# Attention's weights without GpSimd: the tenth score tile on ScalarE and VectorE, the sum over heads on TensorE

### What does this kernel compute?

```python
qf, kf, vf = ...      # per head: queries, keys, values
scores = jnp.einsum('bntk,bnsk->bnts', qf, kf) / (np.float32(np.sqrt(Hs * Ws)) * temperature)
p_attn = jax.nn.softmax(scores, axis=-1)
av = jnp.einsum('bnts,bnsk->bntk', p_attn, vf)
...
p = _fno_layer(av, Pcw, Psw, H, W)     # its skip part is a sum over heads
```

### What does the change do?

GpSimd's program is removed from the stage. The tenth tile is formed as the other nine are, so that each head has ten ScalarE products and ten VectorE multiply-adds, five in each part. For the sum over heads, ScalarE writes once per head a 128 x 128 diagonal matrix `diag` (the identity times `pv` of the head), and TensorE multiplies the untransposed weights with it in each `turn`, accumulating over all 32 heads in two banks of PSUM that no other operation of the stage uses. After the last head VectorE copies the two banks to `t.at`. The loop has two heads peeled in front and three behind in place of one and four.

```diff
-    scaled, second = free.take(B, N), free.take(B * N)
+    diag = free.take(3, N)
...
-    shared = tiles - 1
-    parts = (range(0, shared // 2), range(shared // 2, shared))
+    parts = (range(0, tiles // 2), range(tiles // 2, tiles))
...
             run(dve, head)
-
-        @block.gpsimd
-        def _(pool):
...
+            dve.wait_ge(s.sc_turned, 2 * HEADS)
+            for b in range(B):
+                dve.tensor_copy(t.at[:, b, :], m.ps[4 + b][:, 0:N])
...
             def scores(n, three, b):
                 pe.wait_ge(s.sc_left, n + 1)
-                pe.wait_ge(s.sc_pool, 3 * n + 3)
...
-            def turn(n, b):
+            def turn(n, three, b):
                 u = 2 * n + b
                 pe.wait_ge(s.sc_probs, u + 1)
                 pe.wait_ge(s.sc_kept, u + 1)
+                pe.wait_ge(s.sc_diag, n + 1)
+                pe.matmul(m.ps[4 + b][:, 0:N], probs[:, b, :], diag[:, three, :], start=(isinstance(n, int) and n == 0),
+                          stop=(isinstance(n, int) and n == HEADS - 1))
                 pe.transpose(m.ps[2 + b][:, 0:N], probs[:, b, :], m.consts["eye"][:, :]).then_inc(s.sc_turned, 1)
...
+            def weight(n, three):
+
+                act.activation(diag[:, three, :], m.consts["eye"][:, :], ACT.Identity, scale=t.pv[:, ds(n, 1)]).then_inc(s.sc_diag, 1)
...
                 if within(n, 2):
                     first_half(n + 2, (three + 2) % 3, 1)
+                    weight(n + 2, (three + 2) % 3)
                 keep(n, 0)
...
             for n in range(2):
                 for part in range(2):
                     first_half(n, n, part)
+                weight(n, n)
             run(act, head)
```

More of the change, by code:

```diff
@@ L1008, in attention_weights @@
     free = Arena(m.X, t.free_start)
-    scaled, second = free.take(B, N), free.take(B * N)
+    diag = free.take(3, N)
     neg, total, inv = q.take(B), q.take(B), q.take(B)
-    shared = tiles - 1
-    parts = (range(0, shared // 2), range(shared // 2, shared))
+    parts = (range(0, tiles // 2), range(tiles // 2, tiles))
     def run(eng, head):
-        head(0, 0)
+        for n in range(2):
+            head(n, n)
         with eng.Fori(0, (HEADS - 5) // 3) as n3:
             for three in range(3):
-                head(3 * n3 + 1 + three, (1 + three) % 3)
-        for n in range(HEADS - 4, HEADS):
+                head(3 * n3 + 2 + three, (2 + three) % 3)
+        for n in range(HEADS - 3, HEADS):
             head(n, n % 3)
@@ L1131, in head @@
                 if within(n, -1):
-                    turn(n - 1, 1)
+                    turn(n - 1, (three + 2) % 3, 1)
                 scores(n, three, 1)
-                turn(n, 0)
+                turn(n, three, 0)
             run(pe, head)
-            turn(HEADS - 1, 1)
+            turn(HEADS - 1, (HEADS - 1) % 3, 1)
         @block.scalar
@@ L1784, in fourier_operator @@
         s = parallel_sems(m, "x1_out affine_in head_in head_step head_done sp_stage sp_u sp_u_sb sp_modes sp_inner sp_outer g_weighted g_sum "
-                          "sc_half sc_left sc_raw sc_dve sc_neg sc_exp sc_probs sc_turned sc_kept sc_pv sc_pool "
+                          "sc_half sc_left sc_raw sc_dve sc_neg sc_exp sc_probs sc_turned sc_kept sc_diag "
                           "sk_norm sk_stage sk_turned sk_sb sk_prod sk_done "
```

### Where does the old version spend its time?

How to read it: one execution, slowest core, us unless ns; L and a number is a source line. 1 busy time by engine, 2 the same in 40 slices (tenths; PEclk the granted TensorE clock), 3 DMA queues, 4 the chain that set the end, 5 groups by cost and what they waited for, 6 DMA issues and landing times. The chain is left out here.

```text
span 2377.7 us, 51544 instructions
## 1 busy us (share of the span) xinstructions
PE 1851.4 (78%) x14100; PEld 1386.1 (58%) x14100; DVE 1671.5 (70%) x4126; ACT 1558.8 (66%) x3843; POOL 595.9 (25%) x653
## 2 busy tenths in 40 slices
PE   3999638677778999999979699000878887689898
PEld 2666427677766999999557477000346633246643
DVE  5777787799966888887445477776568388357446
ACT  2777413377778888887757487764766564576776
POOL 1555241155520000000600000033246421136411
PEclk9999869799999999999989799555999999799999
DMA  4000100300000000000000011432212133222057
GB/s 160 1 0 0 55 0 0 142 1 0 0 1 0 1 0 0 0 0 1 0 1 0 14 66 62 128 97 64 111 75 84 49 124 124 82 88 89 30 181 243
DMA packets 65010, 123.37 MB, mean 52 GB/s; under 512 B 10673, under 2 KB 13745, under 8 KB 63281
## 3 DMA queue, kind: packets, MB, share of 16 engines
q1 hardware_dynamic: 60624, 121.51, 14.7%
q10 hardware_dynamic: 4320, 1.09, 0.2%
HBM read 63.85 MB, written 58.72 MB: 52 GB/s over the span
## 5 line engine op out<-in xcount | busy, mean ns | idle before, releaser
L1369 PE MATMUL bank<-l_pt,X 128*128 128x128 f32 x2176 | 265.7, 275 | 0.0
L1303 DVE SCALAR_TENSOR_TENSOR X<-X 128x256 f32<-128x256 f32 x544 | 227.2, 479 | 45.8 <-ACT X L1332 45.7
L1369 PEld LDWEIGHTS bank<-l_pt,X 128*128 128x128 f32 x2176 | 254.3, 192 | 0.0
L1332 ACT ACTIVATE X<-X 128x256 f32 (+1 forms) x544 | 231.9, 500 | 3.3 <-PEq L1184 3.3
L1482 ACT ACTIVATE l_q<-X,l_pt 128x128 f32 (+1 forms) x384 | 157.2, 482 | 31.9 <-POOL l_q L1736 20.6
L1119 PE MATMUL bank<-X,l_q 128*128 128x128 f32 x1280 | 158.3, 280 | 12.6 <-DVE l_q L1040 10.5
L1119 PEld LDWEIGHTS bank<-X,l_q 128*128 128x128 f32 x1280 | 149.7, 194 | 15.4 <-DVE l_q L1040 10.8
L1411 POOL TENSOR_TENSOR Y<-Y,X 128x512 f32 x32 | 39.9, 1267 | 465.3 <-ACT X L1446 465.3
L1040 DVE SCALAR_TENSOR_TENSOR l_q<-X,l_q 128x256 f32<-128x256 f32 x288 | 148.1, 576 | 3.3 <-ACT l_q L1145 3.3
L2115 PE MATMUL bank<-l_ws_parts,l_pj_high 64*128 64x256 f32 x1024 | 126.7, 307 | 29.6 <-POOL l_pj_low L2100 13.3
L1358 PE MATMUL bank<-c_eye,X 128*128 128x128 f32 x1088 | 142.9, 275 | 5.6 <-DVE X L1303 5.6
(11 more groups left out here) (307 smaller groups left out, 5101.8 us busy)
## 6 DMA issues: line engine op xcount, KB each, us to landing
chunks_kept<-l_nz_x SPq DMA_DIRECT2D x64, 256.0 KB, 2.0
gates_kept<-l_pj_g SPq DMA_DIRECT2D x64, 256.0 KB, 2.0
l_ot_x<-chunks_kept SPq DMA_DIRECT2D x64, 256.0 KB, 3.4
l_ot_g<-gates_kept SPq DMA_DIRECT2D x64, 256.0 KB, 3.8
X<-in_x SPq DMA_DIRECT2D x4, 2048.0 KB, 14.4
x_kept<-Y SPq DMA_DIRECT2D x8, 1024.0 KB, 10.6
chunks_kept<-l_q SPq DMA_DIRECT2D x32, 256.0 KB, 2.0
l_q<-chunks_kept SPq DMA_DIRECT2D x32, 256.0 KB, 2.6
```

The costliest lines, as they stand in the source:

```text
L1303: last = dve.scalar_tensor_tensor(out=values[:, g % 2, n, :], in0=t.xs_flat[:, ds(2 * p + 1, 1), :].rearrange("p a n -> p (a n)"), scalar= ...
L1332: ins = act.activation(values[:, g % 2, n, :], t.xs_flat[:, ds(2 * p, 1), :].rearrange("p a n -> p (a n)"), ACT.Identity, scale=t.v[:, ds( ...
L1369: mm = pe.matmul(m.ps[4 + 2 * par + b][:, 0:N], v_sb[:, g % 2, b, n * P:(n + 1) * P], t.pt[:, b, 4 * g + n, :], start=(g == 0 and n == 0), ...
```

### How fast was the old version?

| what | value |
|---|---|
| median of 3 runs (lowest to highest) | 2380.98 us (2378.34 to 2383.61) |
| the profiled execution's own time, and its span in the profile | 2379.5 us, 2377.7 us |
| busy in the whole span: PE, DVE, ACT, POOL | 1851.4, 1671.5, 1558.8, 595.9 us |
| `attention_weights` in the span | from 454.6 us (first GpSimd tile) to 681.0 us |
| its first and last score matmul (L1119) start | 463.0 us, 676.7 us |
| its end: last copy of ScalarE (L1156) ends | 679.4 us |
| its end: last addition of GpSimd (L1104) ends | 681.0 us |

### What was predicted before the run?

VectorE was taken to bound the stage, busy 29.02 of 30 us, with TensorE nearly binding next. A loop gain of 19 us, with small start and end terms, gave 2381 - 19 = 2362 us, range 2355 to 2371 us.

### Faster or slower?

Run time went down by 0.77%.

| | before | after |
|---|---|---|
| median of the runs compared (lowest to highest) | 2379.70 us (2378.34 to 2383.61) | 2363.69 us (2361.98 to 2368.85) |
| ratio, with its 95% interval | | 0.9923 (0.9909 to 0.9938) |
| the profiled execution's own time, and its span | 2379.5 us, 2377.7 us | 2368.85 us, 2366.8 us |
| the stage, from its first operation (table load or first tile) to the next stage's first matmul | 454.6 to 681.5, 226.9 us | 456.3 to 666.2, 209.9 us |
| one head in the loop, mean of 25 | 6.68 us | 6.23 us |

The kernel is faster by 0.77%, 16.0 us by the medians. The stage alone lost 17.0 us. The profiled execution of after is the highest of its four; its excess lies outside the stage: it enters the stage 1.7 us late, and in a later loop of inverse transforms the granted clock is 0.96 (1090 to 1173 us), where the kernel before has 1.00 (1105 to 1185 us).

The account below looks back on a forecast made before the run.

Parts of the forecast that it names:

- The main cause: Attention stage: GpSimd's operations slow VectorE's multiply-adds, 0.65 us each against 0.42; silencing GpSimd gives 5.96 us per head, gaining 0.68.
- two halves of one head: Old trace: the half with four multiply-adds takes 3.66 us, mostly beside GpSimd; the half with five takes 2.98.
- the closed ring: Loop: scores through maximum, multiply-adds, normalising, transpose and scores again, with TensorE nearly binding next, takes 6.0 to 6.15 us.
- The step that missed: Loop: a head takes 6.1 us against a mean of about 6.7, gaining 0.6 x 32 = 19 us.
- VectorE's undisturbed head: Loop: a head made of two halves like the faster old one, 2 x 2.98 = 5.96 us.
- The sum: Whole kernel: 2381 - 19 = 2362 us, with later stages unchanged behind a barrier.
- The start: Start of the stage: one more tile and two diagonals cost about 0.8 us.
- The end: End of the stage: GpSimd's tail goes and two short VectorE copies run beside ScalarE's last copy, gaining about 1 us.
- GpSimd's tail: End of the stage: GpSimd's work of 1.6 us behind ScalarE's last copy, which the change removes.
- The way to end slower: TensorE, nearly always busy, gets a lower clock; at 0.8, about 7 us per head, near 2391 us; slower: chance 0.03.

### Why was the prediction right, and where a step of it missed?

The change made the kernel faster by 16.0 us (ratio 0.9923, 0.9909 to 0.9938), and the prediction had said 2362 us, with 2355 to 2371 us as the range, for 2363.69 us measured. The cause is the one forecast; the gain in the loop was put too large, and those at the start and the end of the stage too small.

**The main cause, and the prediction had it.** VectorE bounded the attention stage, and GpSimd's element-by-element operations on SBUF slowed it. The prediction read this from two halves of one head: four multiply-adds beside a busy GpSimd took 2.58 us, five beside a mostly idle one 2.09 us. With GpSimd's work left out of the old kernel, and with it TensorE's wait for its tile, the multiply-add's mean fell from 575 to 479 ns, a head from 6.68 to 5.97 us and the kernel by 26.6 us. With the same GpSimd work put back into the new kernel on tiles that nobody reads, so that it delayed nobody by a wait, five multiply-adds took 3.63 us in place of 2.07 and the kernel 2428.64 us, against 2382.20 us for the old kernel measured beside it. Waits on GpSimd's results were no part of the gain in the loop: the old trace shows none of another engine. They count only at the end of the stage (below).

**What kind of contention it is.** With GpSimd running fills that only write (and two single-column products a head), the multiply-adds stayed at 480 ns and the head at 6.24 us. Before the change, VectorE's operation with one of its two inputs in PSUM, and its reduction, showed no slowing at all (340 and 286 ns, 344 and 286 after), though GpSimd was beside nearly all of them. The multiply-add, with two full-size inputs in SBUF, took 712 ns with GpSimd beside more than half of it and 476 ns with none. The normalising, with one such input, was slowed too: 459 ns beside GpSimd, 286 ns alone. So it takes certain forms of VectorE's operations and a GpSimd operation that is not a mere fill; that it is the reading of SBUF that counts is not shown apart from the kind of operation. The Trainium skill, page "SBUF — State Buffer", section "Who interferes with whom", has this rule: a VectorE instruction with two SBUF inputs contends with a GpSimd instruction that reads SBUF, not with one that only writes it. The multiply-adds here agree. The same section says of VectorE's two-port modes that one engine holds the shared pair for the whole instruction and the other "fully blocks"; no run here shows which mode an operation was in. In the run with only the tenth tile moved, two GpSimd operations of 0.61 and 0.79 us in the profile added 0.84 us to five multiply-adds, 0.42 us each, which is less than their length.

**TensorE stays behind VectorE, but touches it.** The prediction said that the closed ring of scores, maximum, normalising and transpose would be 6.0 to 6.15 us and that the diagonal products add 0.25 us each. They do add two records to each transpose. Leaving them out of the loop took 0.09 us off a head (6.23 to 6.15 us): in two halves of six the maximum waits for the scores, and those halves are 3.12 us with the product and 2.98 without. So most of the product's cost is hidden.

**The step that missed: 6.1 us per head, a gain of 0.6 us times 32.** A head takes 6.23 us, and the gain is 0.45 us. VectorE's undisturbed head is 5.97 us, as forecast (5.96); but in the loop 0.26 us come on top. 0.09 us are the diagonal product. 0.14 us are the boundary of VectorE's own loop: once in three heads a half takes 3.40 us in place of 2.98, since 0.62 us pass from the start of the normalising to the start of the next maximum in place of 0.20. With only the tenth tile moved to VectorE the same 0.62 us stand there, although the scores had ended 1.16 us before, so it is no wait for TensorE. The last 0.03 us are a half of 3.07 us behind the boundary, whose cause stays open. The sum had no term for the boundary. The old kernel had the same 0.62 us there against 0.37 elsewhere (0.08 us per head), and they were in its mean of 6.7 us; but the new head of 5.96 us was put together from twice a half that has no boundary. From the first to the last maximum the stage went from 209.3 to 194.5 us: 14.9 us gained where the sum had 19.

**The small terms.** The start was forecast to cost 0.8 us (one more tile, two diagonals) but gained 0.85 us: up to the first maximum it took 13.07 us and now takes 12.22. The prediction overlooked that the multiply-adds of the start were slowed as well: 13 of them took 6.92 us, 0.53 each, and the first 10 of now 15 take 4.06, 0.41 each. The end was forecast to give 1 us, through GpSimd's tail behind ScalarE's last copy, and gave 1.3 (4.49 to 3.20 us from the last maximum to the next stage's first matmul). Two misses of opposite sign, 4.1 us too much in the loop and 1.9 us too little at the ends, left the total close: that 2362 came within 2 us of the measured time is in part luck.

**The way to end slower did not come.** The prediction's strongest case was a lower granted clock for a busier TensorE. It stayed at 1.00, with TensorE busy 27.6 of 30 us. The clock did fall, to 0.90, in the run with GpSimd's old work put back, where TensorE waited about 2 us at a time for VectorE; there twenty records of scores under the lower clock took 4.01 us in place of 2.40. That is the level of 1.2 GHz for part of the time, and it came behind idling, not behind load. The Trainium skill, page "TensorE: Matmul & The Clock Gate", section "Part 1: The HAM clock gate", has the full rate as the state of a busy array; this agrees.

**Each half of the change alone is worth little or less.** With only the sum moved to TensorE the kernel took 2375.16 us (ratio 0.9966), with only the tenth tile moved to VectorE 2386.96 us (ratio 1.0020, slower). What GpSimd cost VectorE per head can be worked out from the means of the slowed operations, 479 ns and 286 ns being undisturbed: 1.05 us in the old kernel for five GpSimd operations, still 0.82 us with three of them left, and 0.8 us with two left. That is 0.21, 0.27 and 0.4 us for each GpSimd operation; the two that were left in the last case fell wholly within multiply-adds. The saving of 0.2 to 0.25 us does not pay for the tenth multiply-add of 0.42 us; that of 1.05 us with GpSimd silent does.

### What carries over to other kernels?

GpSimd is no free helper beside a VectorE that bounds the stage with operations of two SBUF inputs: compare the duration of one and the same VectorE operation under a busy and under an idle GpSimd before placing work there, and price each GpSimd operation at what it adds to VectorE (here 0.21 to 0.42 us), not at zero. When a new cycle is put together from pieces of the old trace, put in the boundary of the loop too: it shows there as one longer piece per iteration (here 0.62 us in place of 0.20 on VectorE), and a piece taken from the middle of an iteration lacks it. Two halves of such a change should be judged together, since here each alone brought 0.3% or lost 0.2%, and both together brought 0.8%.

### What did the runs show of the hardware that was not expected?

- One GpSimd operation of 0.61 to 0.79 us on 128x256 fp32 values adds 0.42 us to a run of five VectorE multiply-adds with both inputs in SBUF (2.91 us for two of them, against 2.07); in the old kernel the cost per GpSimd operation was 0.21 us, where part of its five fell under VectorE operations that are not slowed.
- The in-place product by a column (128x128, one full-size SBUF input) was slowed as well: 459 ns with GpSimd beside it, 286 ns without. The maximum's operation with its second input in PSUM was not (340 ns beside GpSimd).
- GpSimd fills of 128x256 fp32, 0.31 us each, cost VectorE nothing.
- A slower VectorE can cost twice: once by itself, and once by the granted clock of TensorE, which fell to 0.90 over 140 us when its waits grew to about 2 us.
- The start of a new iteration of VectorE's loop cost VectorE 0.42 us (0.62 us in place of 0.20 between the same two operations), once in three heads, with GpSimd silent and with GpSimd running.
